# Result transfers of a recurrent stage: sixteen per lane by time slot, or eight per lane by batch

### Which function is being tuned?

```python
def reference(x, adj, ...):            # x: (128, 128, 128) = batch, time, feature
    h = jnp.maximum(_layernorm(x), 0.0); x = x + _L0_gnn_ref(h, adj, ...)   # two products, batch norms
    h = jnp.maximum(_layernorm(x), 0.0); x = x + _L1_gnn_ref(h, ...)        # attention over edges
    h = jnp.maximum(_layernorm(x), 0.0); x = x + _L2_gnn_ref(h, adj, ...)   # eigenvectors of a Laplacian
    h = jnp.maximum(_layernorm(x), 0.0)
    return x + _L3_gnn_ref(h, adj, ...)

def _L3_gnn_ref(x, adj, Wg0, bg0, Wg1, bg1, Wih, Whh, bih, bhh):
    h = relu(adj @ (x @ Wg0 + bg0)); h = relu(adj @ (h @ Wg1 + bg1))
    for p in range(1, 5):              # windows of p steps; the last state of each replaces h there
        nw = 128 // p
        wins = h[:, :nw * p, :].reshape(128 * nw, p, 128)
        last = _lstm_last(Wih[p - 1], Whh[p - 1], bih[p - 1], bhh[p - 1], wins)
        h = h.at[:, jnp.arange(nw) * p + (p - 1), :].set(last.reshape(128, nw, 128))
    return h
```

### What does the change do?

Each lane of a turn goes out in 8 transfers instead of 16. A transfer was one time slot of the 16: 8 neighbouring partitions, 8 batches, 32 KB. Now it is one batch: 16 partitions, every eighth one, 64 KB. Every contiguous piece is 512 bytes in both forms, and the bytes, their places and the waits in front of the first transfer of a lane are the same; the counts that SP waits for follow the number of transfers.

```diff
                 for l in range(LLANES):
                     sp.wait_ge(res, part_of(i, 1, l))
-                    for t in range(NB):
-                        sp.dma_start(out[i * (LLANES * LB) + l * LB:i * (LLANES * LB) + (l + 1) * LB, t:P:NB, :],
-                                     xr[i % 2][t * LB:(t + 1) * LB, l * W:(l + 1) * W].rearrange("b (j d) -> b j d", d=P)).then_inc(stored, 16)
+                    for b in range(LB):
+                        sp.dma_start(out[i * (LLANES * LB) + l * LB + b, :, :].rearrange("(j t) d -> t j d", t=NB),
+                                     xr[i % 2][b:P:LB, l * W:(l + 1) * W].rearrange("t (j d) -> t j d", d=P)).then_inc(stored, 16)
                 if i + 2 < LTURNS:
-                    sp.wait_ge(stored, 16 * NB * LLANES * (i + 1))
+                    sp.wait_ge(stored, 16 * LB * LLANES * (i + 1))
                     load(i + 2)
-            sp.wait_ge(stored, 16 * NB * LLANES * LTURNS)
+            sp.wait_ge(stored, 16 * LB * LLANES * LTURNS)
```

### What did one profiled run look like?

How to read it: one execution, slowest core, us unless ns; L and a number is a source line. 1 busy time by engine, 2 the same in 40 slices (tenths; PEclk the granted TensorE clock), 3 DMA queues, 4 the chain that set the end, 5 groups by cost and what they waited for, 6 DMA issues and landing times. The chain is left out here.

```text
span 2164.1 us, 35944 instructions
## 1 busy us (share of the span) xinstructions
PE 1784.5 (82%) x9135; PEld 1395.8 (64%) x9135; DVE 1667.2 (77%) x6963; ACT 1211.9 (56%) x2947; POOL 116.8 (5%) x335
## 2 busy tenths in 40 slices
PE   3689889899858882999829999997698998899894
PEld 2567667667623331666527888885488788778884
DVE  5899999999998897777575666664677887888774
ACT  1255555555446671777614666665566666666662
POOL 0001111111000000000021111110000000000000
PEclk7555555555679996999959999999799999999997
DMA  4200000000000000000000111112101101110111
GB/s 113 65 1 0 0 0 0 0 0 0 1 1 1 1 1 1 2 2 3 8 5 11 29 19 25 23 19 42 66 1 40 40 10 31 40 19 23 38 20 20
DMA packets 48348, 39.02 MB, mean 18 GB/s; under 512 B 6333, under 2 KB 41854, under 8 KB 47998
## 3 DMA queue, kind: packets, MB, share of 16 engines
q1 hardware_dynamic: 48254, 37.89, 8.1%
HBM read 20.57 MB, written 17.30 MB: 18 GB/s over the span
## 5 line engine op out<-in xcount | busy, mean ns | idle before, releaser
L1736 ACT ACTIVATE ls_g<-ls_gates,ls_lbias 128x256 f32<-128x256 f32 (+2 forms) x624 | 304.0, 563 | 71.0 <-PE ls_gates L1698 44.4
L1665 PE MATMUL ls_gates<-ls_Xhi,ls_Wih_hi 128*128 128x256 f32 (+2 forms) x624 | 210.9, 350 | 65.0 <-DVE ls_Xhi L1835 45.8
L1665 PE MATMUL ls_gates<-ls_Xhi,ls_Wih_lo 128*128 128x256 f32 (+2 forms) x624 | 206.8, 344 | 0.0
L1665 PEld LDWEIGHTS ls_gates<-ls_Xhi,ls_Wih_hi 128*128 128x128 f32 x624 | 125.7, 201 | 78.2 <-DVE ls_Xhi L1835 50.2
L644 ACT ACTIVATE eig_mu<-eig_pS,tiny 128x1 f32<-128x1 f32 x126 | 32.9, 261 | 244.0 <-PE eig_pS L711 244.0
L1484 ACT ACTIVATE g_lane<-g_B 128x512 f32<-128x512 f32 x128 | 76.4, 597 | 122.4 <-PE g_B L1558 67.9
L1665 PE MATMUL ls_gates<-ls_Xlo,ls_Wih_hi 128*128 128x256 f32 (+2 forms) x624 | 140.7, 343 | 2.2 <-DVE ls_Xlo L1840 2.0
L1782 ACT ACTIVATE ls_g<-ls_c 128x512 f32<-128x512 f32 (+2 forms) x144 | 70.2, 488 | 128.6 <-DVEq L1821 128.6
L718 PE MATMUL eig_pP<-IAQ,eig_u 128*128 128x128 f32 x252 | 95.5, 480 | 48.9 <-DVE eig_u L495 47.0
L1665 PEld LDWEIGHTS ls_gates<-ls_Xhi,ls_Wih_lo 128*128 128x128 f32 x624 | 125.6, 201 | 8.3
L718 PEld LDWEIGHTS eig_pP<-IAQ,eig_u 128*128 128x128 f32 x252 | 59.8, 295 | 105.2 <-DVE eig_u L495 105.2
(11 more groups left out here) (482 smaller groups left out, 4901.7 us busy)
## 6 DMA issues: line engine op xcount, KB each, us to landing
rest<-x SPq DMA_DIRECT2D x128, 64.0 KB, 2.4
ls_xr<-rest SPq DMA_DIRECT2D x8, 1024.0 KB, 5.0
out<-ls_xr SPq DMA_DIRECT2D x256, 32.0 KB
raw_Wih<-in_Wih SPq DMA_DIRECT2D x1, 1024.0 KB, 4.8
raw_Whh<-in_Whh SPq DMA_DIRECT2D x1, 1024.0 KB, 6.8
scratch<-g_lane SPq DMA_DIRECT2D x32, 16.0 KB
g_lane<-scratch SPq DMA_DIRECT2D x1, 512.0 KB, 3.7
L_W<-in_L_W SPq DMA_DIRECT2D x2, 128.0 KB
```

What stands on the lines that cost most here:

```text
L1665: return nc.tensor.matmul(G[l][:, q, 0:n].rearrange("p (w b) -> p w b", b=LB), Wx[w][:, w0 + q * P:w0 + (q + 1) * P], view(X(i, l, part), ...
L1736: return nc.scalar.activation(g[l][GATE[q]][:, 0:n], G[l][:, GATE[q], 0:n], ACT.Tanh if q == "g" else ACT.Sigmoid, bias=bias[:, (skip - 1) ...
```

### How fast was the old version?

| what | value |
|---|---|
| median of 3 runs (lowest, highest) | 2167.99 us (2167.02, 2168.37) |
| the profiled execution: its time, its span | 2165.76 us, 2164.1 us |
| busy over the span | PE 1784.5 us (82%), DVE 1667.2 us (77%), ACT 1211.9 us (56%), POOL 116.8 us (5%) |
| transfers to `out` | 256 of 32 KB |
| mean traffic over the span | 18 GB/s |

### What was expected?

It took SP's issuing of the last turn's 32 transfers, 0.677 us each, to bound the tail. Sixteen fewer save 10.8 us, the rest up to 1.2 more; summed as 11 us off 2168, 2157.0 us, range 2154.5 to 2161.0.

### Did it help?

Change in run time: -0.60%.

| | before | after |
|---|---|---|
| median (lowest to highest) | 2167.67 us (2167.02 to 2168.37, 4 runs) | 2155.35 us (2153.87 to 2156.19, 4 runs) |
| span of the profiled execution | 2164.1 us | 2154.2 us |
| row of issues after the last turn | 22.96 us for 32 | 10.19 us for 16 |
| end of DVE's last addition to end of span | 23.41 us | 10.40 us |

The ratio is 0.9940, with a 95% interval of 0.9928 to 0.9953: the change is faster by 12.3 us, or 0.6%.

What follows compares the result with a forecast made beforehand.

Steps and rivals of the forecast that it cites:

- transfers inside the turns are off the path: LSTM stage, inside a turn: engines wait for their own chain; SP's wait before loads is only 10.6 us over six turns.
- the cost of an issue does not grow with its pieces: Last turn's issues on SP: one with twice the pieces was taken to cost 0.60 to 0.68 us, against 0.677 us before.
- The price of an issue: Tail after DVE's last addition: 0.60 to 0.68 us per new issue; sixteen issues less at 0.677 us save 10.8 us.
- up to 1.2: Tail after the last addition: microseconds that the sixteen remaining issues may save in addition to the 10.8 us.
- a neighbour that only looked alike: Stores to `rest`, taken as price model: 64 KB from 16 partitions in 512-byte pieces, 0.600 us to issue, 2.4 to land.
- the transfer engines would be 60% busy at twice the rate: Tail: the transfer engines, 29% busy at 46 GB/s before, would be some 60% busy at twice the rate and hold it.
- The way to the other side: Tail: issues cost 1.35 us or pieces crowd at 46 GB/s; tail stays 23 us, time 2169 us; slower had chance 0.02.

### Why was the prediction right?

**The main cause: the kernel ends on a row of transfer issues, and the change halved their number.** After the last addition no compute engine has work; SP issues the result's last megabyte, one transfer after another. 32 issues took 22.96 us, 16 take 10.19. The tail from the last addition's end to the end of the span went from 23.41 to 10.40 us, and the median from 2167.67 to 2155.35 us. With the new form in the last turn alone and the old one in the seven before it, the kernel took 2154.09 us and its tail 10.42 us, so all of the gain lies there. With each new transfer cut in two, so that there are 32 again from the same spread partitions, the row was 20.33 us and the time 2164.66 us. With 16 transfers of 64 KB, but from eight neighbouring partitions as before (and the pieces in other places of the output), the row was 12.47 us and the time 2159.59 us. So the smaller number alone gave some 8 us and the other partitions alone some 3; together, 12.3. Issuing a part of the row from another engine, which would test the same bound from another side, was not tried.

**That transfers inside the turns are off the path: right.** The run with the new form in the last turn alone shows it: 2154.09 us, with the rows inside the turns at 23 us as before. SP's wait in front of the loads went from 10.6 to 8.7 us in six turns, and in neither trace does a compute engine wait for those loads.

**That the cost of an issue does not grow with its pieces: right.** From the same sixteen spread partitions, 32 KB cost 0.635 us per issue in a row and 64 KB 0.637.

**The price of an issue, 0.60 to 0.68 us, so that sixteen issues less save 10.8 us and the sixteen that stay up to 1.2 more, summed as 11: right in kind, too small by 2 us of the tail.** The instruction's own 0.677 us left out a gap of 0.04 us that stands between any two issues in a row. The row gives the better price, 22.96 / 32 = 0.7175 us. Sixteen issues less are 11.5 us, sixteen that stay at 0.637 us save 1.3 us more, and start and landing 0.2: 13.0 us of tail, of which the medians show 12.3. The 1.3 us was in the text as "up to 1.2" and then left out of the sum. The forecast of 2157.0 us was 1.65 us above the measured time and inside its range of 2154.5 to 2161.0.

**The price was borrowed from a neighbour that only looked alike.** The earlier stores of the same stage boundary, 64 KB from sixteen neighbouring partitions, took 0.600 us to issue, and the new ones take 0.600 us too. But with the changed kernel's transfers read from sixteen neighbouring partitions, and everything else the same (so that the pieces land in other places), an issue took 0.432 us. So the two equal numbers have different reasons. The new ones pay for the stride; the earlier stores are issued in a hardware loop with addresses from registers, which may be what they pay for, but no run took that apart. The forecast was right here partly by luck.

**That the transfer engines would be 60% busy at twice the rate: too high.** They were 39% busy at 100 GB/s. From the kernel before's 29% at 46 GB/s one would expect 63%. The 29% also says less than the prediction took from it, for it is a share of 16 engines. In the kernel before at most eight packets were in flight at nearly every moment of the last turn, against up to 16 or 17 in the changed one, so it looks like eight engines at work (the counts of packets below say the same), 58% busy. With 64 KB transfers from eight neighbouring partitions the share, at 83 GB/s, was 40.5%, 81% of eight. The room was there, but smaller than 29% suggests. The time of one packet changed too. Over the last turn, the engines' busy time divided by the packets was 46 ns in the kernel before (25.6% of 16 engines over 26.1 us, 2304 packets), 28 ns in the changed one (28.6% over 14.2 us, 2304 packets), and 40 ns with sixteen neighbours (32.3% over 18 us, 2304 packets). Against sixteen neighbours, reading every eighth partition makes a packet cheaper for the engines, and an issue dearer for SP.

**The way to the other side, dearer issues from every eighth partition or pieces that crowd so that the megabyte still leaves at 46 GB/s: its first half exists, at a quarter of the feared size.** Against the old issue the new one became cheaper, 0.637 us for 0.7175. Against one from sixteen neighbouring partitions the stride costs 0.17 us per issue (0.637 against 7.46 / 16 = 0.466 us in a row), 2.7 us over the sixteen, and not the 0.67 us above the old price that the prediction feared. Crowding did not show in the changed kernel: its engines stand idle between transfers. It may have begun with 64 KB transfers from eight neighbouring partitions, where the first issue took 677 ns and later ones up to 840, the row took 12.47 us and the kernel 2159.59 us.

**Why an issue from eight partitions is dearer than one from sixteen** was measured and not explained. In the last turn the rows of before, of the changed kernel and of the 64 KB transfers from eight neighbouring partitions are these, in this order:

```profile
DMA packets 2304, 1.05 MB, mean 40 GB/s; under 512 B 256, under 2 KB 2304, under 8 KB 2304
...
DMA packets 2304, 1.05 MB, mean 74 GB/s; under 512 B 256, under 2 KB 2304, under 8 KB 2304
...
DMA packets 2176, 1.05 MB, mean 55 GB/s; under 512 B 128, under 2 KB 2176, under 8 KB 2176
```

The result's pieces are 512 bytes, so the packets under 512 bytes are not data. There are 256 for the 32 transfers of before, 8 each; 256 for the 16 of the changed kernel, 16 each; and 128 for the 16 from eight partitions, 8 each. Read as one packet from each engine that completes its share, they give the number of engines that a transfer uses. The Trainium skill, page "DMA: Bandwidth & Descriptors", section "Why a DMA increments its semaphore by 16 and not by 1", says that a transfer issued from SP runs on the largest number of engines up to 16 that divides the slowest dimension of both sides, and that with fewer than 16 the issuing sequencer writes the rest of the increment itself. The first half agrees with these counts of 8 and 16. That the second half is what makes 677 ns out of less would fit, but no run here shows it.

### What carries over to other kernels?

When the last megabyte leaves after the compute engines are done, look at the timeline of the issuing engine: if its issues stand in one unbroken row while the transfer engines have gaps, the number of issues is the price, and it falls by putting more pieces into each. Take the price of one from the length of the row divided by its count, not from the instruction's duration, and take it from an issue with the same partitions, stride and addressing. Read the busy share of the transfer engines together with how many of them a transfer uses. The same change in the middle of the kernel, where SP waits for compute anyway, was worth nothing here.

### What did the runs show of the hardware that had not been expected?

- What an issue costs follows which partitions it reads, not its bytes. The instruction took 677 ns from 8 neighbouring partitions (32 KB, and 64 KB for the first one), 595 to 600 ns from 16 partitions at a stride of eight (32 or 64 KB), and 432 ns from 16 neighbours (64 KB). The first issue of the last turn, with no transfer under way, has the same order: 677, 554 and 316 ns.
- The same stride that makes an issue dearer makes the packets cheaper: 28 ns of engine time each against 40 from 16 neighbours, both over 16 engines. From 8 neighbours they took 46 ns at 46 GB/s and 38 ns at 83 GB/s (27.1% over 19 us, 2176 packets), so there a higher rate did not make them dearer. The Trainium skill, page "SBUF — State Buffer", section "Door 1: The DMA port swizzle", says that transfer bandwidth depends on how many of 16 ports the partitions reach; by its table 16 neighbours from a multiple of 16 on reach 4 and every eighth partition reaches 8. The direction agrees with the 40 and 28 ns; no run here separates the ports from other effects of the stride.
- Which of the two counts depends on what bounds. Here the issues did, and the neighbours were faster by 2.5 us of the tail (7.86 against 10.40 us), although their engines were 76% busy and not 39%.
